# A last expert layer with each head's weights as one block, four heads on chip, and the turn of the next head ahead of the products

### What does this kernel compute?

```python
def _moe_attn(x, Wq, Wk, Wv, Wo, Wsel_v, Wsel_o):       # x: 128 tokens of 256
    q = _rope(jnp.einsum('bsd,hdp->bhsp', x, Wq))
    k = _rope(jnp.einsum('bsd,hdp->bhsp', x, Wk))
    gv = _gate(x, Wsel_v)                               # sigmoid, the best 2 of 8 kept
    v = jnp.einsum('bsd,bhse,hedp->bhsp', x, gv, Wv)    # Wv: 16 x 8 x 256 x 64
    att = jax.nn.softmax(jnp.einsum('bhsp,bhtp->bhst', q, k) / np.sqrt(P), axis=-1)
    o = jnp.einsum('bhst,bhtp->bhsp', att, v)
    go = _gate(x, Wsel_o)
    return jnp.einsum('bhsp,bhse,hepd->bsd', o, go, Wo) # Wo: 16 x 8 x 64 x 256
```

### What was edited?

A head's weights are laid out ahead of the kernel so that each of the 128 partitions gets 4 KB that lie together in HBM, for both tables; one transfer then brings a head. There are four slots in place of two, and a load waits for the products of the head four before it. The areas behind the slots move up by the 2048 elements that the slots take. The value loop is unrolled by four; its two PSUM banks stay. In the output loop TensorE turns head h + 1 before it multiplies head h, and VectorE gates head h + 1 before it copies head h, by the helper `tile_slots` that other layers use.

```diff
         o4 = area(15616, 1024)
-        wst = area(16640, 2, 1024)
-        gv = area(18688, 2, 512)
...
+        HEADS_IN = 4
+        wst = area(16640, HEADS_IN, 1024)
+        gv = area(20736, 2, 512)
...
+        head_in = [sem(f"head_weights_loaded{i}") for i in range(HEADS_IN)]
...
                 def load(h, u, first):
                     if not first:
-                        sp.wait_ge(done, h - 1)
+                        sp.wait_ge(done, h - (HEADS_IN - 1))
                     elif ph:
-                        sp.wait_ge(hv_done, 16)
-                    src = d[table][bass.ds(h, 1), :, :, :]
-                    if ph == 0:
-                        for c in range(2):
-
-                            sp.dma_start(wst[:, u, c * 512:c * 512 + 512].rearrange("p (e n) -> p e n", e=8),
-                                         src[:, :, c * 128:c * 128 + 128, :].rearrange("o e p n -> p (o e) n")
-                                         ).then_inc(head_in[u], 16)
-                    else:
-                        for c in range(2):
-                            sp.dma_start(wst[:, u, c * 512:c * 512 + 512].rearrange("p (k n) -> p k n", k=2),
-                                         src[:, c * 4:c * 4 + 4, :, :].rearrange("o (k e) q n -> (e q) (o k) n", e=2)
-                                         ).then_inc(head_in[u], 16)
-                load(0, 0, True)
-                load(1, 1, True)
-                with sp.Fori(1, 8) as i:
-                    load(i * 2, 0, False)
-                    load(i * 2 + 1, 1, False)
+                        sp.wait_ge(hv_done, 16 - HEADS_IN + 1 + u)
+                    sp.dma_start(wst[:, u, :], d[table][bass.ds(h, 1), :, :].rearrange("o p n -> (o p) n")
+                                 ).then_inc(head_in[u], 16)
+                for u in range(HEADS_IN):
+                    load(u, u, True)
+                with sp.Fori(1, 16 // HEADS_IN) as i:
+                    for u in range(HEADS_IN):
+                        load(i * HEADS_IN + u, u, False)
...
             def values(h, u):
-                pe.wait_ge(head_in[u], (h - u) * 16 + 32)
-                mm(ps[:, 6 + u, :], [(xnT[:, c, :], wst[:, u, c * 512:c * 512 + 512]) for c in range(2)]
+                pe.wait_ge(head_in[u], (h - u) * (16 // HEADS_IN) + 16)
+                if not isinstance(h, int) or h > 1:
+                    pe.wait_ge(hv_mul, h - 1)
+                mm(ps[:, 6 + u % 2, :], [(xnT[:, c, :], wst[:, u, c * 512:c * 512 + 512]) for c in range(2)]
                    ).then_inc(hv_done, 1)
-            values(0, 0)
-            values(1, 1)
-            with pe.Fori(1, 8) as i:
-                pe.wait_ge(hv_mul, i * 2 - 1)
-                values(i * 2, 0)
-                pe.wait_ge(hv_mul, i * 2)
-                values(i * 2 + 1, 1)
+            for u in range(HEADS_IN):
+                values(u, u)
+            with pe.Fori(1, 16 // HEADS_IN) as i:
+                for u in range(HEADS_IN):
+                    values(i * HEADS_IN + u, u)
...
-            def out(h, u, stop=False):
+            def turned(h, u):
                 pe.wait_ge(ho_mul, h + 1)
-                transposes(ps[:, 2 + u, :], gv[:, u, :], 4).then_inc(ho_T, 1)
+                if not isinstance(h, int) or h > 1:
+                    pe.wait_ge(ho_copy, h - 1)
+                transposes(ps[:, 2 + u % 2, :], gv[:, u % 2, :], 4).then_inc(ho_T, 1)
+
+            def out(h, u):
                 pe.wait_ge(ho_copy, h + 1)
-                pe.wait_ge(head_in[u], (h - u) * 16 + 32 + 256)
+                pe.wait_ge(head_in[u], (h - u) * (16 // HEADS_IN) + 16 + 256 // HEADS_IN)
                 for k in range(4):
-                    last = nc.tensor.matmul(ps[:, 4, 0:256], gvT[:, u, k * 128:k * 128 + 128],
-                                            wst[:, u, k * 256:k * 256 + 256], start=False, stop=stop and k == 3,
+                    last = nc.tensor.matmul(ps[:, 4, 0:256], gvT[:, u % 2, k * 128:k * 128 + 128],
+                                            wst[:, u, k * 256:k * 256 + 256], start=False, stop=False,
                                             skip_group_check=True)
                 last.then_inc(ho_done, 1)
-            with pe.Fori(0, 7) as i:
-                out(i * 2, 0)
-                out(i * 2 + 1, 1)
-            out(14, 0)
-            out(15, 1, True)
+            tile_slots(pe, 16, HEADS_IN, (turned, 1), (out, 0))
...
-            def out(h, u, first):
-                if not first:
+            def gated(h, k):
+                if not isinstance(h, int) or h > 1:
                     dve.wait_ge(ho_T, h - 1)
-                nc.vector.tensor_tensor(heads(gv[:, u, :], 8), bc(o4[:, bass.ds(h * 64, 64)], 1, 8),
-                                        bc(gs[:, bass.ds(128 + h * 8, 8)], 2, 64), ALU.mult).then_inc(ho_mul, 1)
+                nc.vector.tensor_tensor(heads(gv[:, k % 2, :], 8), bc(o4[:, bass.ds(h * 64, 64)], 1, 8),
+                                        bc(gs[:, bass.ds(h * 8 + 128, 8)], 2, 64), ALU.mult).then_inc(ho_mul, 1)
+
+            def out(h, k):
                 dve.wait_ge(ho_T, h + 1)
-                if not first:
+                if not isinstance(h, int) or h > 1:
                     dve.wait_ge(ho_done, h - 1)
-                nc.vector.tensor_copy(gvT[:, u, :], ps[:, 2 + u, :]).then_inc(ho_copy, 1)
-            out(0, 0, True)
-            out(1, 1, True)
-            with dve.Fori(1, 8) as i:
-                out(i * 2, 0, False)
-                out(i * 2 + 1, 1, False)
+                nc.vector.tensor_copy(gvT[:, k % 2, :], ps[:, 2 + k % 2, :]).then_inc(ho_copy, 1)
+            tile_slots(dve, 16, HEADS_IN, (gated, 1), (out, 0))
...
+               l3f_Wv=np.ascontiguousarray(np.asarray(a["L3_ffn_Wv"]).reshape(16, 8, 2, 128, 64).transpose(0, 3, 2, 1, 4)
+                                           ).reshape(16, 128, 1024),
+               l3f_Wo=np.ascontiguousarray(np.asarray(a["L3_ffn_Wo"]).reshape(16, 4, 2, 64, 256).transpose(0, 2, 3, 1, 4)
+                                           ).reshape(16, 128, 1024))
```

More of the change, by code:

```diff
@@ L2050, in program @@
         o4 = area(15616, 1024)
-        wst = area(16640, 2, 1024)
-        gv = area(18688, 2, 512)
[L2053 to L2057, removed]
+        HEADS_IN = 4
+        wst = area(16640, HEADS_IN, 1024)
+        gv = area(20736, 2, 512)
+        gvT = area(21760, 2, 512)
+        src1 = area(22784, 256)
+        src1T = area(23040, 2, 128)
+        hid = area(23296, 1024)
+        head_in = [sem(f"head_weights_loaded{i}") for i in range(HEADS_IN)]
         hv_done, hv_mul, hv_sum, ho_mul, ho_T, ho_copy, ho_done = (
@@ L2525, in arrays_of @@
                l0f_w1=a["L0_ffn_w1"], l0f_w2=a["L0_ffn_w2"],
-               l1f_keys=np.concatenate([np.asarray(a["L1_ffn_key_in"]), np.asarray(a["L1_ffn_key_out"])], axis=1), l3f_Wv=a["L3_ffn_Wv"], l3f_Wo=a["L3_ffn_Wo"])
+               l1f_keys=np.concatenate([np.asarray(a["L1_ffn_key_in"]), np.asarray(a["L1_ffn_key_out"])], axis=1),
+               l3f_Wv=np.ascontiguousarray(np.asarray(a["L3_ffn_Wv"]).reshape(16, 8, 2, 128, 64).transpose(0, 3, 2, 1, 4)
+                                           ).reshape(16, 128, 1024),
+               l3f_Wo=np.ascontiguousarray(np.asarray(a["L3_ffn_Wo"]).reshape(16, 4, 2, 64, 256).transpose(0, 2, 3, 1, 4)
+                                           ).reshape(16, 128, 1024))
     for l in LAYERS[:upto]:
```

### What does the profiler show before the change?

The page is one execution under the profiler, slowest core; times in us unless marked ns, Lnnn a source line. Parts: engine busy times, 40 slices in busy tenths (PEclk is TensorE's granted clock), DMA queues, the critical chain, the costliest instruction groups (busy, mean ns, idle before and its releaser), DMA issues.

```text
span 3313.7 us, 56766 instructions
## 1 busy us (share of the span) xinstructions
PE 2612.6 (79%) x21348; PEld 1566.4 (47%) x21348; DVE 1721.0 (52%) x2171; ACT 1537.3 (46%) x1927; POOL 499.1 (15%) x346
## 2 busy tenths in 40 slices
PE   5887994859998620688899999999973777899446
PEld 2334553712246520333477776777762332555324
DVE  6997774294443347699422222222225899000553
ACT  4886890042354200111366665666620777897000
POOL 2220000000000026000233333333310221000000
PEclk8998996755579855899999999999985999999778
DMA  4648871640000035111122222222202455775232
GB/s 154 192 160 196 200 185 53 229 135 0 0 0 0 32 105 153 50 45 53 43 71 71 71 70 66 71 71 71 71 13 102 152 165 153 153 150 138 45 78 90
DMA packets 197378, 319.79 MB, mean 97 GB/s; under 512 B 49133, under 2 KB 141193, under 8 KB 195993
## 3 DMA queue, kind: packets, MB, share of 16 engines
q1 hardware_dynamic: 192152, 301.54, 32.2%
q0 software_dynamic: 5120, 16.78, 1.7%
HBM read 265.14 MB, written 53.12 MB: 96 GB/s over the span
## 4 chain that ended last, share of the span: by engine, by line
PE 60%; DVE 24%; issue 9%; ACT 3%; POOL 2%; DMA 1%; DVEq 1%; SPq 0%; ACTq 0%; POOLq 0%
PE ps L205 30%; PE ps L876 12%; PE ps L523 5%; PE ps L514 5%; DVE big L578 4%; DVE newmax L953 4%; DVE big L588 3%; PE ps L1461 2%; POOL big L1893 2%; PE ps L194 1%; ACT big L431 1%; PE ps L1161 1%; PE ps L2139 1%; PE ps L477 1%; DVE big L640 1%
## 5 line engine op out<-in xcount | busy, mean ns | idle before, releaser
L205 PE MATMUL ps<-big 128*128 128x512 f16 (+6 forms) x3820 | 813.9, 356 | 69.6 <-POOL big L696 49.7
L205 PEld LDWEIGHTS ps<-big 128*128 128x128 f16 (+3 forms) x3820 | 372.0, 109 | 463.7 <-issue 202.4
L975 DVE TENSOR_TENSOR big<-big 128x1024 f16<-128x1024 f32 x196 | 240.2, 1225 | 587.5 <-ACT big L795 587.5
L876 PE MATMUL ps<-big 128*128 128x193 f16 x4704 | 424.3, 246 | 0.0
L431 ACT ACTIVATE big<-ps 128x1024 f32<-128x1024 f32 x392 | 400.4, 1025 | 43.1 <-PE ps L514 16.3
L876 PEld LDWEIGHTS ps<-big 128*128 128x128 f16 x4704 | 398.0, 97 | 46.8 <-DVE big L975 0.5
L999 POOL TENSOR_TENSOR big<-big 128x578 f16<-128x578 f32 x196 | 291.3, 1487 | 804.5 <-ACT big L801 804.5
L794 ACT ACTIVATE big<-ps 128x1024 f16<-128x1024 f32 x196 | 200.8, 1025 | 307.8 <-PE ps L205 307.8
L578 DVE TENSOR_REDUCE big<-ps 128x896 f32 (+1 forms) x224 | 243.3, 1086 | 15.6 <-PE ps L477 11.2
L523 PE MATMUL ps<-big 128*17 128x128 f32 x6272 | 247.1, 275 | 5.1 <-DVE big L640 1.4
L514 PE MATMUL ps<-big 98*128 98x256 f16 x1568 | 238.6, 275 | 2.7 <-ACT big L431 2.7
(11 more groups left out here) (409 smaller groups left out, 2640.8 us busy)
## 6 DMA issues: line engine op xcount, KB each, us to landing
big<-in_ctx_tiles SPq DMA_DIRECT2D x196, 289.0 KB, 2.7
big<-keys_split SPq DMA_DIRECT2D x336, 112.0 KB
values<-big SPq DMA_DIRECT2D x28, 952.0 KB, 6.8
big<-values SPq DMA_DIRECT2D x56, 476.0 KB
keys_split<-big SPq DMA_DIRECT2D x56, 448.0 KB, 3.5
big<-in_ctxT SPq DMA_DIRECT2D x42, 448.0 KB, 6.9
big<-in_ctxR SPq DMA_DIRECT2D x42, 448.0 KB, 5.9
big<-in_l0f_w SPq DMA_DIRECT2D x16, 1024.0 KB, 7.6
```

Of the source, the lines that this page charges most:

```text
L205: last = nc.tensor.matmul(out, a, b, start=(i == 0), stop=(i == len(pairs) - 1))
L876: last = nc.tensor.matmul(ps[:, 4 + j // 2, j % 2 * 193:j % 2 * 193 + 193], part[:, u, j * 128:j * 128 + 128], src[:, 384:577], start=Fals ...
L975: nc.vector.tensor_tensor(Pl[:, u, :], P[:, u, :], Ph[:, u, :], ALU.subtract).then_inc(lo_done, 1)
```

### What were the times without the change?

| what | before |
|---|---|
| device time, median of 3 runs (lowest, highest) | 3323.9 us (3317.59, 3325.93) |
| the profiled execution, its own time | 3315.47 us |
| the profiled execution, its span | 3313.7 us |
| TensorE busy / VectorE busy | 2612.6 us (79%) / 1721.0 us (52%) |
| granted TensorE clock, mean | 0.859 of full speed |
| last layer: its first product to the end | 3112.11 us to the end |
| transfers of `in_l3f_Wv`, `in_l3f_Wo` | 32 of 256.0 KB each |
| of those, median us from issue to landing | 3.6, 2.8 |

### What happened to the run time?

| what | before | after |
|---|---|---|
| device time, median (lowest, highest), 4 runs each | 3320.74 us (3317.31, 3325.93) | 3284.53 us (3283.49, 3288.2) |
| span of the profiled execution | 3313.7 us | 3281.4 us |

What follows compares the result with a forecast made beforehand. The prediction took weight loads to pace the value loop and the turn, copy and products in order to pace the output loop, with nothing beside them. 16 + 16 = 32 us off 3324 gave 3292 us, 8 in 10 within 3280 to 3307.

Steps and rivals of the forecast that it cites:

- the forecast of 32: Both loops over 16 heads near the end: 16 us less in each, 32 us in sum, 3324 to 3292 us.
- VectorE's 1.87 us a head: Value loop: VectorE needs 0.69 + 1.03 us and about 0.15 us between them for one head.
- 203 GB/s: Value loop: 134 GB/s at share 0.66 taken to full share; loads staying there put both loops at 2.6 us a head, 3307 us.
- the term: Output loop: turning the next head first fills the copy's gap and removes drains, 3.25 to 2.23 us a head, 16 us.
- The way to the other side: Both loops: denser TensorE held at its lower clock, 23 us more, 3347 us; slower given 0.02.
- the sum: Whole kernel: the two loops' gains, 32 us, taken from 3324 us to give 3292 us.

### Why the time fell by 36 us, and what the prediction had right and wrong

The main cause is that both loops over the 16 heads stopped waiting: the value loop for its weights, the output loop for its own copy. In the traces the value loop fell from 48.90 to 31.55 us and the output loop from 56.63 to 37.31, 36.7 us together, and the device time from 3320.7 to 3284.5 us. The prediction had 3324 fall to 3292, 32 us, by 16 in each loop. The loops gave 4.7 us more than that, and in the profiled pair the rest of the kernel took 4.4 back, so that the two spans differ by 32.3 us; that this is the forecast of 32 is luck.

**The value loop: the mechanism right, the size in part by luck.** The prediction said that a slot's reload behind its product sets the pace at 3.2 us a head, that four slots hide it, and that VectorE's 1.87 us a head is next, for about 12 heads: 16 us. Measured were 17.35 us, at 1.95 us a head, with VectorE setting the pace: one head takes it 1.79 us, the next 2.10 with an idle of 0.24 us where its loop turns and waits for its own last sum. By the paces alone, 3.20 to 1.95 us, 12 heads give 15.0 us. Another 1.7 come from one pair of heads that took 8.12 us before in place of 6.40, its eight passes 5.40 us at a granted clock of 0.69 where other pairs took 3.9 at 1.00; no row of the prediction had that. Slots, not layout, carry it. With the old tables and transfers but four slots the loop took 34.54 us, 14.4 of the 17.35 gained; with the new block but two slots it took 44.00, 4.9 gained; with two slots, the old tables and the turn ahead, 48.46.

**The layout: small with four slots.** The prediction took 203 GB/s as what pieces of 256 B could give, 2.6 us a head. With those pieces and four slots a head came every 2.40 us, 218 GB/s, and the block was worth 3.0 us; with two slots it was worth 4.5 us (48.46 against 44.00, both with the turn ahead). In the output loop, where the old pieces are 1 KB, they cost 0.4 us with four slots. With two slots they did not cost at all there: two transfers of 256 KB made that loop 47.54 us and one of 512 KB 49.09, one profile each; the profiles have the smaller ones landing 2.8 us after issue and the large one 3.6 (medians). The page "DMA: Bandwidth & Descriptors" of the Trainium skill, section "Anatomy of one DMA", puts a fixed 2.0 us on a transfer and the bytes at 436 GB/s on top, for transfers issued by GpSimd; an estimate by it is 3.2 us for 512 KB and 2.6 us for 256 KB, both somewhat below what SyncE's transfers took here.

**The output loop: the mechanism right, the term too small.** The prediction had 3.25 us a head fall to 2.23, a turn of 0.48 and products of 1.75 in a row, 16 x 1.02 = 16 us. Measured in a row were 0.44 and 1.73. The traces show 19.3. In the steady part 15 heads went from 3.22 us each (48.3 us from the second head's products on) to 2.12 (31.8 us), 16.5 us, the last of them with no turn behind it; that is the term of the prediction. The step that failed was to let the steady head stand for the first. From the zeroing product to the second head's products the loop took 8.35 us before and 5.49 after. Lines of TensorE's first turns and products, before and then after:

```profile
3231.54 1.06 PE L194 MATMUL ps<-consts,big 128*128 128x128 f32 x4
3233.46 3.78 PE L2139 MATMUL ps<-big 128*128 128x256 f32 x8 [0.86 <-DVE big L2225]
3237.03 1.06 PE L194 MATMUL ps<-consts,big 128*128 128x128 f32 x4
...
3238.87 1.99 PE L2139 MATMUL ps<-big 128*128 128x256 f32 x8 [0.78 <-DVE big L2225]
```

```profile
3216.21 1.92 PE L194 MATMUL ps<-consts,big 128*128 128x128 f32 x8
...
3218.05 2.36 PE L2134 MATMUL ps<-big 128*128 128x256 f32 x8
```

Before, the first head's eight passes took 3.78 us at a granted clock of 0.50 and the second turn 1.06; after, with the second turn already made, the passes took 2.36 at a mean of 0.83: the clock rose in their midst. It is the order that does this. With four slots and the turn late the start took 8.11 us, with two slots and the turn ahead 5.64.

**In the output loop the two parts of the change need each other.** With the late turn, four slots and the block gained 1.2 us in the output loop; with two slots and the old pieces, the turn ahead gained 9.1; both gained 19.3. Two walls stood close together: the order of the work at 3.2 us a head, and behind it a slot's cycle with two slots, 1.99 us of products and 3.66 us of reload for every second head, 2.83 us a head. Each part alone only reaches the other wall. The prediction counted the turn's 16 us without saying that they hang on the slots.

**The way to the other side did not come.** The prediction's rival was a denser TensorE held at its lower clock in both loops, 3347 us. The steady parts of both loops ran at a granted clock of 1.00, the output loop with TensorE busy for 30.00 of 30.00 us. The lower clock is left at the first heads alone: over the whole loops the mean is 0.94 and 0.95, against 0.93 in both before.

**What the sum left out.** It took the rest of the kernel as unchanged. In the profiled pair the rest is 4.4 us longer: 1.1 ahead of the layer, 0.9 between the loops and 2.4 behind the output loop. Between the loops the 32 passes of the attention products took 5.91 us before at a granted clock of 0.61, and 7.09 after at 0.50. Lines of the last feed-forward in the two timelines, before and after:

```profile
3293.17 5.28 PE L205 MATMUL ps<-big,weights_odd 128*128 128x128 f32 x32 [0.58 <-DVE big L2237]
...
3300.57 3.72 PE L205 MATMUL ps<-weights_odd,big 128*128 128x256 f32 x16 [2.11 <-DVE big L2240]
```

```profile
3258.53 6.06 PE L205 MATMUL ps<-big,weights_odd 128*128 128x128 f32 x32 [0.58 <-DVE big L2226]
...
3266.70 5.35 PE L205 MATMUL ps<-weights_odd,big 128*128 128x256 f32 x16 [2.12 <-DVE big L2229]
```

The same 48 passes take 9.00 us before and 11.41 after; the granted clock over these stretches (3293.0 to 3304.5 and 3258.5 to 3272.1) was 0.86 and 0.70. Of the clock's two levels, 1.2 and 2.4 GHz, the stretch after had more of the lower: the last 16 passes took 5.35 us there and 3.72 before. The Trainium skill, page "TensorE: Matmul & The Clock Gate", Part 1, says that the low clock is the default and activity lifts it, and the first head's passes of the output loop before, 3.78 us behind a stretch with long gaps on TensorE against 1.99 for the next head's, agree. Which parts of the change bring the longer rest is open: it was 22.9 to 23.2 us before, with two slots and the block, and with the late turn, and 25.3 to 25.5 us after, with the old pieces, and with the turn alone, one profile each. The whole time fell by 36 us where the spans of the profiled pair differ by 32 because the profiled execution of the kernel before, 3315.5 us, lay 5 us below the median of its runs. What makes its runs differ is not settled: 19 of them lie between 3315.9 and 3335.8 us, and the layers ahead of the change alone ended between 3110.8 and 3120.9 us in the six traces.

### What carries over to other kernels?

A loop over slots has two walls, the order of its own steps and the cycle of a slot (product, then reload), and the time falls only to the higher one: read both before crediting a reorder or a deeper buffer alone. What a slot's cycle allows is read where the engine waits for a transfer; where it waits for something else, the distance between two uses of a slot says nothing on the load. And the first turn of a loop is priced by its own rows, not by the steady one's.

### What did the runs show of the hardware?

The busy share of the DMA engines is no measure of what is left. In the value loop with pieces of 256 B and four slots the window reads:

```profile
3162.00:3181.00 19.00, 15.69 (x32) 5.42 (x32) 14.51 (x17) 0.00 (x0) 0.00 (x0) 1.00 1.32 234
```

A share of 1.32 at 234 GB/s (the first output weights are in it) means that the recorded times of packets overlap, so dividing 134 GB/s by a share of 0.66, as the prediction did for its 203, has no firm footing; that it came near the 218 GB/s measured there is partly luck.

One transfer of 512 KB in blocks of 4 KB landed 3.6 us after issue in the output loop with two slots (median), one of 256 KB in pieces of 1 KB 2.8 us: where a slot's round trip held the loop, two halves in 1 KB pieces did better (47.54 us) than one transfer in 4 KB pieces (49.09). With pieces of 256 B it was the other way, 48.46 us against 44.00 in the value loop.
